# Graph attention over 3000 nodes: another order of TensorE's work in a node-tile step, and other load queues

### Which function is being tuned?

```python
# B = 8 graphs, N = 3000 nodes, F = 64 features, H = 4 heads, OUT = ATT = 16
feats   = einsum('bnf,hfo->bhno', x, kernel)
f_self  = einsum('bnf,hfd->hbnd', x, attention_kernel)
f_other = einsum('bnf,hfd->hbdn', x, attention_kernel_2)
masked = adj * einsum('hbnd,hbdm->hbnm', f_self, f_other)
masked = where(masked >= 0, masked, 0.2 * masked) / 4
masked = masked + where(adj == 0, -1e9, 0)
attn = softmax(masked, axis=-1) * (adj != 0)
y = relu(einsum('bhnm,bhmo->bhno', attn, feats) + bias)
return layernorm(x + concat_heads(y))      # (8, 3000, 64), fp32
```

### What was edited?

In a step the weighted sum is made in two halves of 250 columns, one before the first mask and one after the second. Row scores come as a pair between the two tile scores, and the rest between the masks; the list of row scores per step is another (16 steps of four, 6 of five, one of two, one of none), and the maxima are turned in the last step. The transposes, parts and values of the next graph come in steps 2, 10, then 5, 13, then 7, 17 of a chunk. Query parts have three buffers and are loaded two chunks ahead; adjacency comes in halves of 1500 columns; the row shift goes from SBUF to SBUF by three DMAs instead of through DRAM. The first graph's nodes, transposes and parts have space of their own (in buffers unused then), and ScalarE's queue issues part of the first keys and adjacency.

```diff
-NEXT_ROWS = (0,) + (5, 4) * 9 + (5, 5, 5) + (0,) * 2
+NEXT_ROWS = (2,) + (4, 4, 4, 5) * 5 + (4, 5) + (0,)
...
-        q_sb = sb("q_sb", [128, 2, HEADS, SPAN + 8], bf16)
+        q_sb = sb("q_sb", [128, 3, HEADS, SPAN + 8], bf16)
-        adj_in = sb("adj_in", [ROWS, 2, N])
+        adj_in = sb("adj_in", [ROWS, 2, N // 2])
...
+        VISITS = {"X": (2, 10), "Q": (5, 13), "V": (7, 17)}
...
             def move_shift(chunk):
                 a = chunk % 2
                 sp.wait_ge(shift_step, (chunk + 1) * SHIFT_STEPS)
-                sp.dma_start(shift_dram[a, :, :].rearrange("k (g p) -> g k p", p=ROWS), shift_parts[:, a, :, :]
-                             ).then_inc(shift_stored, 16)
-                sp.wait_ge(shift_stored, (chunk + 1) * 16)
                 if chunk >= 2:
                     sp.wait_ge(tile_masked, (chunk - 1) * TILES * 2)
-                sp.dma_start(diag[ROWS:128, a, :, :, :].rearrange("k r h p -> k (r h p)"), shift_dram[a, :, :]
-                             ).then_inc(shift_loaded[a], 16)
+                for k in range(3):
+                    sp.dma_start(diag[ROWS + k:ROWS + k + 1, a, :, :, :].rearrange("k r h p -> k (r h) p"),
+                                 shift_parts[:, a, k, :]).then_inc(shift_loaded[a], 16)
...
-            def weigh(chunk, t):
+            HALF = SPAN // 2
+            def weigh(chunk, t, half):
...
+                cols = slice(half * HALF, (half + 1) * HALF)
                 for h in range(HEADS):
-                    last = pe.matmul(sums_ps[VW * h:VW * h + VW, 0:SPAN], v_sb[:, b % 2, h, t, :],
-                                     probs[0:ROWS, quad % 2, h, :], start=(t == 0), stop=(t == TILES - 1),
-                                     tile_position=(0, VW * h))
-                last.then_inc(weighted, 1)
+                    last = pe.matmul(sums_ps[VW * h:VW * h + VW, cols], v_sb[:, b % 2, h, t, :],
+                                     probs[0:ROWS, quad % 2, h, cols], start=(t == 0 and half == 0),
+                                     stop=(t == TILES - 1), tile_position=(0, VW * h), skip_group_check=True)
+                if half == 1:
+                    last.then_inc(weighted, 1)
...
+                    before = (chunk, t - 1) if t > 0 else (chunk - 1, TILES - 1)
                     tile_score(chunk, t, 0)
-                    for i in rows[0:1]:
+                    for i in rows[0:2] if t > 0 else []:
                         row_score(chunk + 1, i)
+                    if t == TILES - 1 and chunk + 1 < ALL_CHUNKS:
+                        turn_maxima(chunk + 1)
                     tile_score(chunk, t, 1)
-                    for i in rows[1:3]:
-                        row_score(chunk + 1, i)
+                    if before[0] >= 0:
+                        weigh(*before, 0)
                     tile_mask(chunk, t, 0)
-                    for i in rows[3:]:
+                    for i in rows[2:] if t > 0 else rows:
                         row_score(chunk + 1, i)
                     tile_mask(chunk, t, 1)
-                    if t > 0:
-                        weigh(chunk, t - 1)
-                    elif chunk > 0:
-                        weigh(chunk - 1, TILES - 1)
+                    if before[0] >= 0:
+                        weigh(*before, 1)
                     if t == 1 and chunk >= 1:
                         turn_sums(chunk - 1)
-                    if t == TILES - 2 and chunk + 1 < ALL_CHUNKS:
-                        turn_maxima(chunk + 1)
-                    for step in steps_in(chunk):
-                        if t == TILES - 3:
+                    for n, step in enumerate(steps_in(chunk)):
+                        if t == VISITS["X"][n]:
                             visit_nodes(*step)
-                        if t == TILES - 2:
+                        if t == VISITS["Q"][n]:
                             visit_parts(*step)
-                        if t == TILES - 1:
+                        if t == VISITS["V"][n]:
                             visit_values(*step)
```

More of the change, by code:

```diff
@@ L86, in gat_kernel @@
         x_prep = sb("x_prep", [ROWS, 2, BLOCKS, F])
-        xT = sb("xT", [F, 2, SPAN])
-        parts = sb("parts", [128, 2, 3, SPAN], bf16)
+        xT = sb("xT", [F, SPAN])
+        parts = sb("parts", [128, 3, SPAN], bf16)
         rest = sb("rest", [128, SPAN])
+        x_first = v_sb[:, 1, :, :, :].rearrange("p h t c -> p (h t c)")[:, 0:TILES * F].rearrange(
+            "p (t f) -> p t f", f=F)
+        xT_first = probs[0:F, :, :, :].rearrange("p a h n -> p (a h n)")
+        parts_first = k_sb[:, 1, :, :].rearrange("p h n -> p (h n)")[:, 0:STEPS * 3 * SPAN].rearrange(
+            "p (s t n) -> p s t n", s=STEPS, t=3)
         tile_ps = [ctx.enter_context(nc.psum_tensor(f"tile{i}", [128, 2, 512], fp32)) for i in range(2)]
@@ L100, in gat_kernel @@
         pads_made = sem("pads_made")
+        x_first_loaded = [sem(f"x_first_loaded{s}") for s in range(STEPS)]
         x_prep_loaded = [sem(f"x_prep_loaded{a}") for a in range(2)]
@@ L104, in gat_kernel @@
         prep_third = sem("prep_third")
[L105 removed]
+        parts_stored = sem("parts_stored")
         passed = sem("passed")
         k_loaded = [[sem(f"k_loaded{a}_{h}") for h in range(HEADS)] for a in range(2)]
[L109 removed]
+        q_loaded = [sem(f"q_loaded{a}") for a in range(3)]
         adj_loaded = [sem(f"adj_loaded{a}") for a in range(2)]
@@ L159, in ring_order @@
                 yield "Q", 0, s
+            for s in range(STEPS):
                 yield "V", 0, s
@@ L181, in alone, with load_adj, load_k @@
             engine.sem_inc(passed, 1)
+        def load_adj(engine, i):
+            row, half = divmod(i, 2)
+            if i >= 2:
+                engine.wait_ge(pen_ready, i - 1)
+            for lo, hi in ((0, 112), (112, ROWS)):
+                engine.dma_start(adj_in[lo:hi, half, :],
+                                 adj_rows[row * ROWS + lo:row * ROWS + hi, half * (N // 2):(half + 1) * (N // 2)]
+                                 ).then_inc(adj_loaded[half], 16)
+        def load_k(engine, b, h):
+            if b >= 2:
+                engine.wait_ge(tile_scores, (b - 1) * CHUNKS * TILES * 2)
+            for g in range(8):
+                first = ((b * 2 + 1) * HEADS + h) * HEAD_ROWS + K_PART[g] * ATT
+                engine.dma_start(k_sb[g * ATT:(g + 1) * ATT, b % 2, h, 0:N], qk_rows[first:first + ATT, :]
+                                 ).then_inc(k_loaded[b % 2][h], 16)
         @block.sync
@@ L198, in store_parts @@
                                  [b, t, :, :, s * SPAN:(s + 1) * SPAN],
-                                 parts[:, k % 2, t, :]).then_inc(parts_stored[k % 2], 16)
+                                 parts_of(b, s)[:, t, :]).then_inc(parts_stored, 16)
             def parts_all_stored(b):
[L202 to L210, removed]
+                sp.wait_ge(parts_stored, (b + 1) * STEPS * 48)
             def load_q(chunk):
                 b, c = divmod(chunk, CHUNKS)
-                if chunk >= 2:
-                    sp.wait_ge(tile_scores, (chunk - 1) * TILES * 2)
+                if chunk >= 3:
+                    sp.wait_ge(tile_scores, (chunk - 2) * TILES * 2)
                 for lo, rows in ((0, 48), (48, 48), (96, 32)):
-                    sp.dma_start(q_sb[lo:lo + rows, chunk % 2, :, 0:SPAN],
+                    sp.dma_start(q_sb[lo:lo + rows, chunk % 3, :, 0:SPAN],
                                  qk_rows[b * 2 * HEADS * HEAD_ROWS:(b * 2 + 1) * HEADS * HEAD_ROWS,
@@ L220, in load_q @@
                                  .rearrange("(h r) n -> r h n", h=HEADS)[0:rows, :, :]
[L221 to L229, removed]
+                                 ).then_inc(q_loaded[chunk % 3], 16)
             def load_x(chunk):
@@ L258, in _ @@
                          w_other.rearrange("h f d -> f h d")).then_inc(const_loaded, 16)
-            load_step(0, 1)
             sp.dma_start(w_v[:, :].rearrange("f (h d) -> f h d", h=HEADS),
                          w_feat.rearrange("h f d -> f h d")).then_inc(const_loaded, 16)
+            for s in range(1, STEPS):
+                load_first(s)
             for s in range(STEPS):
-                if s + 2 < STEPS:
-                    load_step(0, s + 2)
                 store_parts(0, s)
-                if s == 2:
-                    load_adj(0)
-                    load_adj(1)
             parts_all_stored(0)
             load_q(0)
[L271 to L274, removed]
+            load_k(sp, 0, 0)
+            load_k(sp, 0, 2)
+            load_q(1)
+            for step in steps_in(0):
+                load_step(*step)
+            load_x(0)
             for r in range(BLOCKS):
@@ L284, in _ @@
                 b, c = divmod(chunk, CHUNKS)
+                if chunk + 2 < ALL_CHUNKS:
+                    load_q(chunk + 2)
                 if chunk + 1 < ALL_CHUNKS:
[L286 to L295, removed]
-                for step in steps_in(chunk):
-                    load_step(*step)
```

(96 more changed lines are left out.)

67 lines of the change are left out of this document (38 added, 29 removed).

### What did one profiled run look like?

How to read it: one execution, slowest core, us unless ns; L and a number is a source line. 1 busy time by engine, 2 the same in 40 slices (tenths; PEclk the granted TensorE clock), 3 DMA queues, 4 the chain that set the end, 5 groups by cost and what they waited for, 6 DMA issues and landing times.

```text
span 5028.6 us, 96097 instructions
## 1 busy us (share of the span) xinstructions
PE 4745.6 (94%) x37776; PEld 2110.2 (42%) x37776; DVE 3155.3 (63%) x10272; ACT 4281.7 (85%) x4689; POOL 906.7 (18%) x734
## 2 busy tenths in 40 slices
PE   5999999999999999999999999999999999999997
PEld 1344444444444444444444444444444444444443
DVE  4666666666566666666666666666666666666660
ACT  0788888888888898888888888888888888898888
POOL 4021112111211111111211121112111221111110
PEclk9999999999999999999999999999999999999999
DMA  5233323252323423323333252323432234222310
GB/s 127 57 96 85 85 55 87 70 112 55 81 68 89 86 68 73 83 70 86 83 72 75 63 114 55 83 64 78 100 81 57 72 93 94 62 71 68 81 31 3
DMA packets 162094, 381.56 MB, mean 76 GB/s; under 512 B 90392, under 2 KB 133400, under 8 KB 137640
## 3 DMA queue, kind: packets, MB, share of 16 engines
q1 hardware_dynamic: 161640, 375.40, 31.6%
HBM read 350.19 MB, written 25.15 MB: 75 GB/s over the span
## 4 chain that ended last, share of the span: by engine, by line
PE 74%; ACT 19%; issue 5%; DVE 1%; DMA 1%; SPq 1%; POOL 0%; POOLq 0%; DVEq 0%; ACTq 0%
PE sums_ps L652 22%; PE tile L636 20%; ACT tile L407 19%; PE tile L625 17%; PE row L606 12%; PE row L585 1%; DVE unread L470 1%; PE row L592 1%; PE row L663 1%; PE row L577 0%; DMA x_prep<-in_x 0%; DMA adj_in<-in_adj 0%; SPq L228 0%; PE row L615 0%; DMA q_sb<-qk_parts 0%
## 5 line engine op out<-in xcount | busy, mean ns | idle before, releaser
L470 DVE CUSTOM_DVE_ANT_0 unread<-row,pen 125x500 bf16<-125x500 f32 x4608 | 2868.5, 676 | 1408.5 <-PE row L606 1381.3
L407 ACT ACTIVATE tile<-tile 125x1000 f32<-125x1000 f32 x2304 | 2171.7, 986 | 725.3 <-PE tile L625 725.1
L415 ACT ACTIVATE probs<-tile 125x1000 f32<-125x1000 f32 x2304 | 2198.5, 1018 | 4.9 <-PE tile L636 4.8
L636 PE MATMUL tile<-diag,pen 128*128 128x125 bf16 x18432 | 1440.5, 220 | 207.8 <-ACT tile L407 151.2
L606 PE MATMUL row<-k_sb,q_sb 128*128 128x500 bf16 x4608 | 1489.4, 378 | 34.7 <-DVE block_max L470 17.7
L636 PEld LDWEIGHTS tile<-diag,pen 128*128 128x128 bf16 x18432 | 1047.9, 98 | 1059.0 <-ACT tile L407 996.6
L625 PE MATMUL tile<-q_sb,k_sb 128*128 128x500 bf16 x4608 | 1332.5, 376 | 0.3 <-ACT probs L415 0.3
L652 PE MATMUL sums_ps<-probs,v_sb 125*32 125x500 f32 x9216 | 1206.5, 596 | 0.2 <-ACT probs L415 0.2
L625 PEld LDWEIGHTS tile<-q_sb,k_sb 128*128 128x128 bf16 x4608 | 362.7, 97 | 1114.5 <-ACT probs L415 844.3
L340 POOL TENSOR_SCALAR pen<-adj_in 125x3000 bf16<-125x3000 f32 x192 | 516.6, 2691 | 1618.1 <-PE tile L636 1424.4
L606 PEld LDWEIGHTS row<-k_sb,q_sb 128*128 128x128 bf16 x4608 | 451.3, 98 | 449.7 <-DVE block_max L470 62.7
(11 more groups left out here) (42 smaller groups left out, 671.7 us busy)
## 6 DMA issues: line engine op xcount, KB each, us to landing
adj_in<-in_adj SPq DMA_DIRECT2D x192, 1312.5 KB
adj_in<-in_adj SPq DMA_DIRECT2D x192, 152.3 KB
k_sb<-qk_parts SPq DMA_DIRECT2D x256, 93.8 KB, 5.3
qk_parts<-parts SPq DMA_DIRECT2D x144, 125.0 KB
q_sb<-qk_parts SPq DMA_DIRECT2D x96, 187.5 KB, 3.3
x_prep<-in_x SPq DMA_DIRECT2D x48, 125.0 KB
q_sb<-qk_parts SPq DMA_DIRECT2D x48, 125.0 KB, 3.5
x_in<-in_x SPq DMA_DIRECT2D x48, 125.0 KB
```

What stands on the lines that cost most here:

```text
L407: act.activation(tile_ps[t % 2][0:ROWS, :, 0:SPAN], tile_ps[t % 2][0:ROWS, :, 0:SPAN], ACT.Prelu, scale=1.0 / SLOPE, alpha=SLOPE).then_inc ...
L415: act.activation(probs[0:ROWS, quad % 2, 2 * half:2 * half + 2, :], tile_ps[t % 2][0:ROWS, :, 0:SPAN], ACT.Exp, scale=SLOPE / ATT ** 0.5). ...
L470: dve.tensor_tensor_reduce(out=unread[:, n % RING, :], in0=row_ps[n % RING][0:ROWS, 0:SPAN], in1=pen[0:ROWS, chunk % 2, r, g * SPAN:(g + 1 ...
L636: last = pe.matmul(tile_ps[half][:, e, r * ROWS:(r + 1) * ROWS], pen[:, chunk % 2, r, t * ROWS:t * ROWS + WIDE], diag[:, chunk % 2, r, 2 * ...
```

### How fast was the old version?

| | before |
|---|---|
| device time, median of 3 runs | 5031.85 us (5028.84 to 5035.64) |
| profiled execution, its own time | 5030.39 us |
| span of the profile | 5028.6 us |
| TensorE matmul busy | 4745.6 us (94%) |
| TensorE weight load busy | 2110.2 us (42%) |
| ScalarE busy | 4281.7 us (85%) |
| VectorE busy | 3155.3 us (63%) |
| GpSimd busy | 906.7 us (18%) |
| granted TensorE clock, mean | 0.998 |

### What did the forecast say?

A TensorE-ScalarE loop bounds steps before, TensorE after: 16 x 3.9 + 6 x 4.1 + 2 x 3.8 = 94.6 us a chunk saves 190 us; edges give back 25, the start saves 15 to 20: 4845 us, range 4720 to 4970.

### Did it help?

Run time went down by 2.8%.

The changed kernel takes 4892.82 us (median of 4 runs, 4891.44 to 4894.22) against 5032.16 us of the kernel before in the same comparison: a ratio of 0.9723, 95% interval 0.9706 to 0.9740, so 139 us or 2.8% less.

A forecast was written before the change was run, and what follows sets the result against it.

The forecast's parts named there:

- a loop, not TensorE's busy share: Node-tile steps: a loop through ScalarE and TensorE, leaky passes, second mask, weighted sum, next scores, sets 4.11 us.
- row scores ride free in it: Node-tile steps before: one with five row scores takes the same 4.11 us as one without any.
- ScalarE's own work: Each step: 4.11 us less 0.41 idle, so ScalarE allows 3.70 us after the change.
- loop A with a half in it: The predicted loop through both engines, with one half of the weighted sum taken out, falls to about 3.65 us.
- What TensorE would then need: TensorE becomes the limit; its matmuls, masks and weighted sum take 3.82 us with four row scores, 4.04 with five.
- cutting the fp32 matmuls and one switch more: Weighted sum: four fp32 pieces of 250 columns instead of two of 500, plus one switch, estimated at 0.1 us.
- The way to a slower kernel: Halved fp32 matmuls cost 0.4 us a step and DVE stalls the row buffers: about 5060 us; chance of slower 0.08.
- under the leaky passes: In each step, one half of the 0.98 us weighted sum and two row scores run while ScalarE does its leaky passes.
- The saving by chunk: A chunk of 24 steps takes 94.6 us instead of 98.6: 4.0 us less, 190 us over 48 chunks.
- 0.5 at its edge: Chunk boundary: later maxima and their shorter DMA path to the masks give back about 0.5 us a chunk, 25 us.
- costs TensorE the same, only spread: Node preparation for the next graph: same TensorE cost as before, only distributed differently.
- The start: Beginning of the run: the preloaded start saves some 15 to 20 us.

### Why was the prediction right, and what it mis-sized?

**The main cause.** An ordinary node-tile step was paced by a loop through TensorE and ScalarE that held the whole weighted sum. The change takes half of the sum out of that loop, and takes two row scores out of a second loop, which now has to hold this half; with both loops short, TensorE's own work sets the step, 3.92 us with four row scores instead of 4.11. Loop A: leaky passes (1.94 us to the second mask), second mask (0.56), whatever of the weighted sum follows it, first tile score and its latency (0.63). With the whole sum (0.98) in it that is 4.11 us, what ordinary steps before took; with a half (0.56) it is 3.69. Loop B: second tile score (0.51), whatever stands before the first mask, first mask and latency (0.66), both exponentials (1.90), 0.04 to the next second score. Before, it held two row scores (0.43) and no part of the sum, 3.54 us by the same pieces (an estimate), and so was not the limit. With a half (0.56) it is 3.67 us; with the whole sum (0.98) 4.09; with a half and two row scores 4.10.

The runs that show it: the kernel before took 5032 us (5028 beside the experiments). With the sum cut in halves and nothing else changed it took 4999, and its steps 4.13 on average, about as long as loop B with a half and two row scores in it. With these two row scores taken out as well, one put ahead of the second tile score and one between the masks, it took 4914. The changed kernel took 4893; with the sum whole after the second mask 5071, its steps with four row scores back at 4.11 (loop A); with it whole before the first mask 5045, the same steps 4.12 (loop B).

**That a loop, not TensorE's busy share, set 4.11 us: right.** The prediction said that a loop through both engines sets the step and that row scores ride free in it. Steps of the last chunk without any row score took the same 4.11 us. After the change they take 3.69 to 3.71 us. That is ScalarE's own work (forecast: 3.70; in the trace after it is busy for 3.69 of 3.69 us from 4815.19 to 4818.88) and also as long as loop A with a half in it (forecast: 3.65), so these two can't be told apart here.

**What TensorE would then need: right in its size, partly by luck.** The prediction added up TensorE's work in a step, 3.82 us with four row scores and 4.04 with five, and estimated 0.1 for cutting the fp32 matmuls and one switch more: 3.92 and 4.14. Measured were 3.92 and 4.13, but two terms cancel. The cut cost 0.14 us (two halves of 0.56 against 0.98) and the pair of bf16 matmuls ahead of the first half 0.08 more than the other pairs (0.51 against 0.43), 0.22 together and not 0.1; the two masks took 0.46 and 0.54, 1.00 together, where at most 0.56 each had been counted, 1.12. It also spoke of four fp32 pieces of 250 columns instead of two of 500, where the change makes eight matmul instructions a step instead of four (before, one of 500 columns for each head). The way to a slower kernel that the prediction named, 0.4 us for the cut and stalls of VectorE, didn't come: VectorE's waits for the adjacency mask are 14.6 us in all, against 24.7 before, and TensorE's waits for VectorE to empty a row buffer 15.0, against 17.7. A 500-column bf16 matmul starts 0.215 us after the one before it (0.43 a pair, at a granted clock of 1.00). By the Trainium skill (TensorE: Matmul & The Clock Gate, Back-to-back issue gap) N/2.4 + 2.5 ns for an isolated matmul would be 211 ns, an estimate from its formula, and the trace agrees within 4 ns; the same section's sustained 131 ns for 512 columns isn't seen here, and the measurement decides.

**The row scores: moved as a matter of course, not priced.** The prediction put "one half of the weighted sum, with two row scores, under the leaky passes" and followed one loop. It didn't see the second, in which row scores standing between the second tile score and the first mask cost as much as the sum does. The total was not hurt, since the change does both, and that is luck as far as the prediction goes: judged by one loop, the cut alone should have given about 4905 us, and it gave 4999.

**The saving by chunk: mis-sized, and this is most of the miss.** Forecast were 187 us less, measured 139, 48 less than that. A chunk without preparation was to save 3.5 us (4.0 less 0.5 at its edge) and saves 2.7 (99.2 to 96.5), 38 us over 48 chunks. About 0.5 of the 0.8 us is the small excess of the steps (16 x 0.02 + 6 x 0.03), and it comes from rounding: the prediction's own terms gave 3.92 and 4.14, and its sum by chunk went on with 3.9 and 4.1. Another 0.5 is the edge of the chunk: the last and first step were to take 2 x 3.8 + 0.5 = 8.1 us and take 4.14 + 4.48 = 8.62. Against that, the turn of the sums in the second step, left out of the sum on both sides, became 0.2 us cheaper (4.63 less 4.11 before, 4.25 less 3.92 after), and step 22 before was 0.1 us longer than counted. The chain of waits of the kernel after at such an edge (start us, us, what; tile L681 is the first mask) shows what the edge costs:

```profile
2021.12 0.26 DVE row_max L518
...
2022.29 0.28 DVE shift L529
...
2023.79 0.59 SPq L261
...
2024.42 0.59 SPq L261
...
2025.05 1.85 DMA diag<-shift_parts_sb
...
2026.94 0.62 PE tile L681 x8
```

And what TensorE waits for there, in all (us, times, longest; row L660 turns the maxima):

```profile
PE row L660 <- DVE row_max L518: 27.5, 48, 1.7
PE tile L681 <- DMA diag<-shift_parts_sb: 23.5, 48, 3.3
```

The row scores end one step later than before (step 22, not 21), the maxima are turned in step 23 and not at the end of step 22, and from their reduction to the first mask of the next chunk 5.8 us pass (2021.12 to 2026.94): the shift's VectorE steps, DMA issues of 0.59 us each on one queue, and 1.85 us for the last to land. Before, TensorE's matmuls waited for this DMA 3 times, 5.2 us in all, and its weight loads 27 times, 35.9 us; now both wait in each of the 48 chunks, the weight loads 46.4 us. That the two waits come in every chunk is shown by these rows; how much an earlier turn would give back was not tried. The kernel before with halves and moved row scores alone, which keeps the old list and the way through DRAM, has its last and first step at 3.69 + 4.05 = 7.74 us against 8.62; over the other 22 steps, where it has 12 with five row scores and the changed kernel 6, the changed kernel takes 1.2 us less (87.9 against 89.1). So most of what the rest of the change gains in a chunk, it loses again at the edge.

**Preparation "costs TensorE the same, only spread": nearly.** A chunk with it is longer than one without by 5.0 us (101.5 against 96.5), before by 4.7 (103.9 against 99.2): 0.3 us in 21 chunks, 6 us. Spreading it brought nothing that shows: with halves and moved row scores in the kernel before, whose preparation stays in the last three steps, such a chunk takes 101.4 us, as long as the 101.5 of the changed kernel.

**The start: 15 to 20 us forecast, 11.7 measured** (first leaky pass at 133.90 instead of 145.64), some 6 us. 38 (chunks), 6 (preparation) and 6 (start) make up the 48 within 2 us.

### What carries over to other kernels?

Where two engines hand a tile back and forth, write down every closed loop, one for each buffer or half, with start-to-start times from the timeline, and ask of each piece of independent work in which loop it stands. A step costs the longest of the loops and of each engine's own work, so a large piece may have to be cut in order to load two loops evenly, even if cutting makes it dearer; and a test is a stretch that lacks some of the work: if it is no faster there, the engine is not the limit. Work placed in the shadow of another engine is free only up to the length of that shadow: with the weighted sum whole again in the changed kernel, one third row score between two masks cost 0.18 us in steps that a loop paced (4.29 against 4.11).

### What was not expected of the hardware?

Eight fp32 matmuls of 250 columns (two records for each of four heads side by side) follow one another so closely that they take 0.56 us to the next instruction's start, against 0.98 for eight of 500: the cut costs 0.07 us for each half, though it doubles the number of weight loads (9216 to 18432, 108 ns each in the profile in both). The weight load group shows that they hide:

```profile
L701 PEld LDWEIGHTS sums_ps<-probs,v_sb 125*32 125x32 f32 x18432 | 363.1, 108 | 597.6 <-issue 459.4
```

Their union is 363.1 us over 1,152 steps, 0.32 a step: in the timeline after, the eight loads of a half cover 0.16 us and start with its matmuls, at 2005.79. The Trainium skill (Perfetto Trace Analysis, Matmuls) says that larger matmuls are more efficient than smaller ones where possible; that agrees in sign (1.12 against 0.98 us), and here the smaller ones were still worth it.
